# Attention: TensorE takes two steps of a head at a time

## What was changed

TensorE handles steps in pairs. In a pair it issues the scores of both steps (four matmuls), then the first unit of maximum scores, then the values of the two steps before, then the remaining units. ScalarE copies the output of the head before after the exponential of step 1 instead of step 0. The number of steps by which a head's last part is taken over into the next (R) is 4 in the half parts as well. No operation is added or taken away.

```diff
--- before.py
+++ after.py
@@ -928,7 +928,7 @@
     HU = 4
     NH = len(batches) * H
     PR = 4
-    R = 4 if part is None else 2
+    R = 4
     EARLY = 3
 
     assert NA == NK
@@ -1091,30 +1091,41 @@
                                    start=(s == 0), stop=(s == NK - 1), skip_group_check=True)
                 mm.then_inc(p_used[s % PR], 1)
 
+            def score(j, u, s):
+
+                n = j * HU + u
+                if s >= 2 or not isinstance(n, int) or n > 0:
+                    pe.wait_ge(exp_done[s % 2], n * (NK // 2) + s // 2)
+                for i in range(2):
+                    key, q = (s * P, i * 512) if KT == 1 else ((2 * s + i) * P, 0)
+                    mm = pe.matmul(ps_b[s % 2][:, i * 512:(i + 1) * 512], kst[u][0:97, key:key + P],
+                                   qst[u][0:97, q:q + 512], start=True, stop=True)
+                mm.then_inc(b_full[s % 2], 1)
+
             def step(j, u, s, left):
+
+
                 n = j * HU + u
+                if s % 2 == 1:
+                    return
+                mine = []
                 if s == 0:
                     for i in range(2):
                         pe.wait_ge(a_free[i], n * (NA + 1) + (NA + 1))
                 if s < NK:
-                    if s >= 2 or not isinstance(n, int) or n > 0:
-                        pe.wait_ge(exp_done[s % 2], n * (NK // 2) + s // 2)
-                    for i in range(2):
-                        key, q = (s * P, i * 512) if KT == 1 else ((2 * s + i) * P, 0)
-                        mm = pe.matmul(ps_b[s % 2][:, i * 512:(i + 1) * 512], kst[u][0:97, key:key + P],
-                                       qst[u][0:97, q:q + 512], start=True, stop=True)
-                    mm.then_inc(b_full[s % 2], 1)
-                    for ahead, a in units[s][:1]:
-                        if left is None or ahead <= left:
-                            unit(j, u + ahead, a)
+                    for k in (s, s + 1):
+                        score(j, u, k)
+                    mine = [(ahead, a) for ahead, a in units[s] + units[s + 1] if left is None or ahead <= left]
+                for ahead, a in mine[:1]:
+                    unit(j, u + ahead, a)
                 if s > 0:
-                    with_v(j, u, s - 1)
+                    for k in (s - 2, s - 1):
+                        with_v(j, u, k)
                 elif not isinstance(n, int) or n > 0:
-                    with_v(*((j, u - 1) if u > 0 else (j - 1, HU - 1)), NK - 1)
-                if s < NK:
-                    for ahead, a in units[s][1:]:
-                        if left is None or ahead <= left:
-                            unit(j, u + ahead, a)
+                    for k in (NK - 2, NK - 1):
+                        with_v(*((j, u - 1) if u > 0 else (j - 1, HU - 1)), k)
+                for ahead, a in mine[1:]:
+                    unit(j, u + ahead, a)
 
                 if s == 0 and not (isinstance(n, int) and n == 0) or s == NK:
                     pj, pu = (j, u) if s == NK else (j, u - 1) if u > 0 else (j - 1, HU - 1)
@@ -1159,7 +1170,7 @@
                 act.activation(p[s % PR][:, :], ps_b[s % 2][:, :], ACT.Exp, scale=SCALE).then_inc(exp_done[s % 2], 1)
                 if (1, NA) in units[s] and (left is None or left >= 1):
                     max_row(j, u + 1)
-                if s == 0 and not (isinstance(n, int) and n == 0):
+                if s == 1 and not (isinstance(n, int) and n == 0):
                     copy_out(*((j, u - 1) if u > 0 else (j - 1, HU - 1)))
 
             def copy_out(j, u):
```

## The program it belongs to

```python
# cross attention: 1024 queries, 2048 keys, per batch and head
scores = jnp.einsum('bhqd,bhkd->bhqk', Q, K) / scale
weights = jax.nn.softmax(scores, axis=-1)
attn = jnp.einsum('bhqk,bhkd->bhqd', weights, V)
...
# self attention, 1024 queries and 1024 keys
attn = jnp.einsum('bqhd,bkhd->bhqk', q, k) / jnp.sqrt(jnp.asarray(hd, x.dtype))
attn = jax.nn.softmax(attn, axis=-1)
attn_out = jnp.einsum('bhqk,bkhd->bqhd', attn, v).reshape(B, S, D)
```

## The kernel as it stood

| what | value |
|---|---|
| time, median of 3 runs | 3993.01 us (3992.35 to 3997.82) |
| the profiled execution: time, span | 3996.88 us, 3995.1 us |
| TensorE matmul (PE) busy | 3472.3 us, 87% |
| VectorE (DVE), ScalarE (ACT), GpSimd (POOL) busy | 58%, 34%, 34% |
| maximum reduction of one half unit, cross attention (DVE L1189) | x1024, 686 ns each |
| exponential of one step, cross attention (ACT L1159) | x512, 1024 ns each |
| ScalarE idle before that exponential | 500.6 us, of it 497.5 us until TensorE's scores |
| mean granted TensorE clock | 0.921 of full |

### One profiled run, no edit

The page is one execution under the profiler, slowest core; times in us unless marked ns, Lnnn a source line. Parts: engine busy times, 40 slices in busy tenths (PEclk is TensorE's granted clock), DMA queues, the critical chain, the costliest instruction groups (busy, mean ns, idle before and its releaser), DMA issues. The chain is left out here.

```text
span 3995.1 us, 39407 instructions
## 1 busy us (share of the span) xinstructions
PE 3472.3 (87%) x13568; PEld 1853.4 (46%) x13568; DVE 2311.7 (58%) x3962; ACT 1343.9 (34%) x1694; POOL 1376.1 (34%) x1381
## 2 busy tenths in 40 slices
PE   8999699999899899959999988998949736796976
PEld 6777433333478633333333337784323213343444
DVE  4442465666453365557888847666857844654542
ACT  2111055555420055513555553102515403241332
POOL 1111000000000000016566660775434777777740
PEclk9999799999999999978999998998979968898987
DMA  6554512221241221134344424425325345222210
GB/s 198 156 160 126 114 32 48 48 43 22 84 148 42 67 86 47 28 84 99 85 100 93 86 53 169 139 85 150 93 68 133 101 114 127 75 56 81 53 49 14
DMA packets 337823, 355.08 MB, mean 89 GB/s; under 512 B 207904, under 2 KB 215008, under 8 KB 337264
## 3 DMA queue, kind: packets, MB, share of 16 engines
q1 hardware_dynamic: 269232, 210.17, 20.0%
q0 software_dynamic: 55168, 136.70, 12.6%
q10 hardware_dynamic: 13248, 5.95, 0.6%
HBM read 255.91 MB, written 96.76 MB: 88 GB/s over the span
## 5 line engine op out<-in xcount | busy, mean ns | idle before, releaser
L518 POOL DMA_INDIRECT smp_rows<-table,smp_idx x1280 | 1295.2, 1012 | 1136.6 <-issue 446.2
L1189 DVE TENSOR_REDUCE cross_mx<-cross_ps_a 128x1 f32<-128x512 f32 x1024 | 659.6, 686 | 293.0 <-PE cross_ps_a L1080 284.1
L1159 ACT ACTIVATE cross_p<-cross_ps_b 128x1024 f32<-128x1024 f32 x512 | 524.3, 1024 | 500.6 <-PE cross_ps_b L1104 497.5
L1090 PE MATMUL cross_ps_o<-cross_p,cross_v 128*33 128x512 f32 x2048 | 540.7, 606 | 0.3
L1080 PE MATMUL cross_ps_a<-cross_kst,cross_qst 96*128 96x512 f32 x1024 | 366.2, 435 | 63.7 <-DVE cross_oT L1244 51.5
L1104 PE MATMUL cross_ps_b<-cross_qst,cross_kst 97*128 97x512 f32 x1024 | 372.8, 445 | 4.8 <-PE cross_ps_o L1090 4.8
L1104 PEld LDWEIGHTS cross_ps_b<-cross_qst,cross_kst 97*128 97x128 f32 x1024 | 155.4, 189 | 386.7 <-issue 384.4
L743 POOL IOTA self_pos_i<- 128x640 int32 x1 | 1.6, 1621 | 943.6 <-POOLq L86 943.6
L1080 PEld LDWEIGHTS cross_ps_a<-cross_kst,cross_qst 96*128 96x128 f32 x1024 | 201.5, 197 | 183.8 <-DVE cross_mx L1189 87.2
L1189 DVE TENSOR_REDUCE self_mx<-self_ps_a 128x1 f32<-128x512 f32 x256 | 164.9, 686 | 105.5 <-PE self_ps_a L1080 103.5
L1159 ACT ACTIVATE self_p<-self_ps_b 128x1024 f32<-128x1024 f32 x128 | 131.1, 1024 | 115.0 <-PE self_ps_b L1104 113.4
(11 more groups left out here) (465 smaller groups left out, 5665.7 us busy)
## 6 DMA issues: line engine op xcount, KB each, us to landing
smp_rows<-table,smp_idx POOLq DMA_INDIRECT x1280
table<-proj_kv POOLq DMA_DIRECT2D x32, 512.0 KB, 8.8
cross_kst<-k_hi SPq DMA_DIRECT2D x64, 256.0 KB, 4.9
moe_raw<-in_L_ffn_W_experts SPq DMA_DIRECT2D x16, 1024.0 KB, 5.7
v<-proj_vo POOLq DMA_DIRECT2D x8, 1056.0 KB, 5.8
cross_v<-v SPq DMA_DIRECT2D x32, 264.0 KB, 6.5
proj_x<-in_ctxT SPq DMA_DIRECT2D x8, 1024.0 KB
k_hi<-proj_kh POOLq DMA_DIRECT2D x8, 1024.0 KB, 4.8
```

Of the source, the lines that this page charges most:

```text
L518: pool.indirect_dma_start(self.rows[u][:, s, :], None, table, bass.IndirectOffsetOnAxis(self.idx[u][:, s:s + 1], 0)).then_inc(self.gathere ...
L1090: mm = pe.matmul(ps_o[u % 2][64 * i:64 * i + V1, :], v[u][:, s if KT == 1 else 2 * s + i, :], p[s % PR][:, i * HALF:(i + 1) * HALF], start ...
L1159: act.activation(p[s % PR][:, :], ps_b[s % 2][:, :], ACT.Exp, scale=SCALE).then_inc(exp_done[s % 2], 1)
L1189: dve.tensor_reduce(mx[:, a, i:i + 1], ps_a[i][:, :], X, ALU.max).then_inc(a_free[i], 1)
```

## Timing with the edit

About level: a run takes 0.29% more time than it did.

The kernel after takes 4003.34 us, median of 20 runs (3998.74 to 4008.53), against 3991.10 us (3987.25 to 3997.82) for the kernel before in as many runs. The ratio is 1.0029 with a 95% interval of 1.0022 to 1.0036: 0.3% slower, where a gain of 1.7% was forecast.

What follows compares the result with a forecast made beforehand. The prediction took TensorE's own stream to bound the kernel where the change acts: 0.28 us saved less 0.10 us given back per pair, 0.18 x 384 = 69 us off, giving 3925 us, range 3870 to 3985.

Steps and rivals of the forecast that it cites:

- the sum: Over cross and self attention, half parts included: 0.28 us saved less 0.10 us given back, 0.18 x 384 pairs = 69 us.
- the wait for VectorE: From a pair's second unit to the next pair's first: sometimes lost beside the samples' pieces, 0.10 us per pair taken back.
- a tie: Second buffer of maximum scores: VectorE done 1.73 us after a unit starts, TensorE wanting it again after 1.75 us.
- The saving by joined groups: TensorE's stream: four groups instead of six per pair, about 0.14 us each, saving at most 0.28 us per pair.
- The head's end: Two units follow each other directly and the second waits for VectorE; a wait was there already, so counted zero.
- 58 of its 69 us: Share of the forecast net saving of 69 us (0.18 us x 384 pairs) that falls on whole heads' 320 pairs.
- The rival that was named: Joining saves nothing, bunched units wait 0.64 us more at each of 80 head ends: about 4044 us; slower given 0.14.

## Review

### Why the prediction was wrong

**The main cause.** In the two half parts of self attention the change also moved the point at which a head's output is finished, from the second to the fourth step of the next head (R of 4 instead of 2). The loads of the head four ahead wait for that output. In the heads that were read they had 9.7 us from their first issue to their first use before; after, TensorE had only 3.7 us of work left when they were issued, and the use came 5.7 us after the issue. So TensorE waited for a load in 11 of 16 heads of each part (17.3 and 21.0 us, none before), and behind 19 of these 22 waits its granted clock was only 0.50 to 0.64 of full on average over the next 4.24 us. With the loads let out at the end of the head's values, and nothing else altered, the changed kernel took 3945.21 us instead of 4003.34, and the half parts 162.5 and 166.0 us instead of 199.0 and 203.2. With the later finish alone, in the kernel with single steps, the time rose to 4024.29 us. With pairs in the whole heads only, it fell to 3951.29.

**The step that failed: the sum left out a term.** The prediction counted the half parts as 64 pairs that save 0.18 us each, as any other pair. It named the waits of TensorE, VectorE and ScalarE, and not the loads, though the diff changes the line that sets R for the half parts only. The term it lacked turned a gain on the half parts into a loss of about 60 us (29.3 + 30.3 us), more than all that the whole heads (cross attention and self attention of batch 0) gained. The forecast for their pairs was about right without it: 64 x 0.18 = 12 us, and with the loads let out earlier the half parts were 14 us shorter than before the change (162.5 and 166.0 against 169.7 and 172.9).

**A term that was mis-sized: the wait for VectorE.** A unit of maximum scores is two matmuls into two buffers, and VectorE must have reduced the second buffer before the next unit's second matmul can write it again. Where only four score matmuls lie between two units, the prediction called this a tie (the buffer ready 1.73 us after a unit starts and wanted after 1.75) and took back 0.10 us per pair. The trace shows 0.27 us lost in the pair that was read. Two sizes were off, each a little. A unit behind values is reduced from 0.53 us after its start on, not 0.44, since that 0.44 was read from a unit behind scores. And four scores behind a unit take 0.91 us, not 0.98. With these the buffer is ready after 1.82 us (0.53 + 1.29) and wanted after 1.68 (0.56 + 0.91 + 0.21), which is 0.14 of the 0.27 us. The rest was not divided up, but the prediction lacked a term beside them: the load of that matmul's weights (0.19 us) waits too. It starts only 0.40 us after the unit's first matmul, while before the change a unit's two loads began 0.22 us ahead of it. So a pair between a head's ends saved about 0.06 us, not 0.18: 4.14 us against 2 x 2.10.

**The saving by joined groups was right.** Four groups in place of six were to save 0.28 us per pair. Without the new wait the pair would take 3.87 us against 4.20, a saving of 0.33; and a pair that does not wait, the one behind the output's transposes, took 3.98 us, a saving of 0.22.

**The head's end was not zero.** The cross attention of batch 0, from its first score to the first matmul into `moe_m` behind it, went from 582.9 to 566.6 us, 1.0 us for each of 16 heads. From score start to score start, one head's pairs took (us, the values that most heads show):

| steps of a head | 0, 1 | 2, 3 | 4, 5 | each pair of 6 to 11 | 12, 13 | 14, 15 |
|---|---|---|---|---|---|---|
| before | 5.04 | 4.55 | 4.20 | 4.22 | 4.29 | 4.84 |
| after | 3.96 | 4.43 | 3.98 | 4.15 | 4.12 | 5.65 |

The three pairs in the middle save only 0.2 us of the 1.0. At the head's end the last pair, with its two bunched units, is 0.81 us longer, and the first pair of the next head 1.08 us shorter: 0.27 us gained where the prediction counted zero. The pairs beside them give the rest.

**Why the gain of the whole heads was hidden.** It is real: the kernel was 43.5 us ahead when the half parts began, and with pairs in whole heads alone the time is 42.7 us below that of the kernel before (3951.29 against 3994.02 in the same runs). The prediction had 58 of its 69 us on these 320 pairs: too high, with the right sign.

**The rival that was named.** The prediction's other way had joining save nothing and the bunched units at 80 head ends add 51 us, to about 4044 us. The measured time lies on that side, but neither of the two holds: joining saved, and with the units still bunched and only the loads earlier, the kernel is 1.2% faster than before.

**How the loss divides.** With the loads let out earlier each half part fits a window 38 us shorter (164 and 168 us, against 202 and 206). In half part a TensorE is idle for 17.1 us less of it, which is the 17.3 us of waits for the load, and its matmuls are busy for 20.9 us less. In half part b it is 14.9 us of idle time and 23.1 us of busy time; the waits for the load were 21.0 us there, but the waits for VectorE are 5.8 us longer without them. So about half of what the late loads cost is waiting, and half is matmuls that took longer, with the clock at 0.87 and 0.84 instead of 0.95 and 0.94. Busy time is modelled and a few records of matmuls are missing, so this split is rough. The lower clock is not needed for a loss: with the later finish alone, half part a lost 15.7 us at the clock that it had before.

**What stays open.** The whole kernel lost 11.2 us of span in the two profiles (4006.3 against 3995.1), not the 59.6 us lost minus 43.5 gained. The stretch between the half parts was 4.2 us longer and the one behind them 9.1 us shorter (811.6 against 820.7). Most of the latter is one wait right behind half part b, where TensorE needs copies of ScalarE that stand behind a piece of the sampled attention: 17.8 us before, 7.1 after. Why the stretch between the parts grew is not known. No run has pairs in the half parts with the early finish (R of 2).

### What to carry to other kernels

A point in the program at which an output is finished is often also the point that frees a buffer and lets a load out. When steps are merged or a take-over is moved, follow each semaphore that it raises to the queue that waits for it, and compare the time from issue to use with the time to landing, in the shortest stage, not in the mean one. If the slack goes, wait for the last reader of the buffer instead of for the finished output: here changing one such wait was worth about 58 us.
And when two producers of a pair stop being evenly spaced, size the wait from a row in the new surroundings (a unit behind values, not behind scores): a margin of 0.02 us says nothing when its terms are off by 0.07 and 0.09.

### What the runs showed of the hardware

In the head that was read, a wait of 1.94 us cost TensorE about as much again behind it: at full granted clock up to the wait and through it (1.00), then 0.60 of full on average over the next 4.24 us, with the eight value matmuls at 3.57 us instead of 1.91, and 1.00 again behind that. The mean is one over a change between the two levels, 1.2 and 2.4 GHz. The Trainium skill, page "TensorE: Matmul & The Clock Gate", section "HAM oscillation — how this bites in real kernels", describes a loop that waits for a DMA in each turn and so starts each turn throttled. The trace agrees in kind: over a half part with such a wait in 11 of 16 heads the granted clock was 0.87 and 0.84, and 0.95 and 0.94 with the waits taken away.

But the wait alone does not settle it. Of the 22 waits for a load in the two half parts after the change (1.03 to 3.46 us), 19 were followed by a mean clock of 0.50 to 0.64 over the next 4.24 us, and three (1.21, 1.25 and 1.34 us) by 1.00. With single steps and the later finish, ten of the 11 waits in half part a (0.64 to 1.55 us) were followed by 1.00 and one (1.74 us) by 0.71, and the clock of the part stayed at 0.96. What makes the difference is not shown.

Joining groups of matmuls is not worth the same at every joint. Four scores took 0.91 us to the next group's start behind a unit of maximum scores, and 1.03 us behind values; eight value matmuls took 1.96 us split in two groups, and 1.84 together.
